# Expert rows by store in token order and gather, in place of scatter: the first of two expert layers in a fused layer kernel

**Profile.** How to read it: one execution, slowest core, us unless ns; L and a number is a source line. 1 busy time by engine, 2 the same in 40 slices (tenths; PEclk the granted TensorE clock), 3 DMA queues, 4 the chain that set the end, 5 groups by cost and what they waited for, 6 DMA issues and landing times.

```text
span 746.3 us, 15933 instructions
## 1 busy us (share of the span) xinstructions
PE 681.7 (91%) x5450; PEld 534.4 (72%) x5450; DVE 525.4 (70%) x1416; ACT 526.0 (70%) x1598; POOL 372.4 (50%) x253
## 2 busy tenths in 40 slices
PE   5881986899999999999999999999999999996793
PEld 3840964777777877777777777777877877774493
DVE  6871524777788788788878787887788786873351
ACT  2660323888888888888888898788888888881231
POOL 4676441544454464647445654645474455543243
PEclk9575999899999999999999999999999999999797
DMA  9972250000000010010001000100000000000230
GB/s 253 336 224 66 68 160 25 14 2 15 1 2 1 2 58 2 1 30 31 1 2 45 8 1 1 39 1 1 16 10 1 1 18 5 1 2 18 75 86 25
DMA packets 37662, 30.76 MB, mean 41 GB/s; under 512 B 4138, under 2 KB 34557, under 8 KB 37584
## 3 DMA queue, kind: packets, MB, share of 16 engines
q1 hardware_dynamic: 32192, 23.14, 10.7%
q0 software_dynamic: 4096, 5.94, 2.3%
q10 hardware_dynamic: 1296, 0.69, 0.3%
HBM read 15.40 MB, written 18.97 MB: 46 GB/s over the span
## 4 chain that ended last, share of the span: by engine, by line
PE 78%; POOL 5%; DVE 5%; issue 5%; DMA 4%; ACT 2%; POOLq 0%; DVEq 0%; SPq 0%; ACTq 0%
PE Z L1127 16%; PE PT L1105 15%; PE SC L1091 13%; PE SC L1074 6%; PE SC L1075 4%; PE SC L1076 4%; POOL disp L352 3%; PE PJ L1138 2%; PE SC L1113 2%; PE PJ L1140 2%; PE PJ L1139 2%; PE SC L1115 2%; PE SC L1114 2%; PE PJ L413 1%; ACT shared L729 1%
## 5 line engine op out<-in xcount | busy, mean ns | idle before, releaser
L621 POOL TENSOR_TENSOR shared<-shared,rsum 128x1024 f32<-128x1024 f32 x128 | 239.9, 1895 | 213.8 <-DVE rsum L914 213.7
L729 ACT ACTIVATE shared<-SC,nbias 128x256 f32<-128x256 f32 x512 | 235.0, 482 | 67.1 <-DVE nbias L905 67.1
L905 DVE TENSOR_REDUCE nbias<-SC 128x2 f32<-128x512 f32 x256 | 160.3, 684 | 10.6 <-PE SC L1091 8.5
L1105 PEld LDWEIGHTS PT<-ident,shared 128*128 128x128 f32 x1024 | 119.2, 141 | 21.0 <-issue 5.6
L1105 PE MATMUL PT<-ident,shared 128*128 128x128 f32 x1024 | 133.8, 274 | 0.0
L729 ACT ACTIVATION_READ_ACCUMULATOR shared<-SC,nbias 128x1 f32 x512 | 109.3, 213 | 0.0
L921 DVE COPY X<-PT 128x512 f32<-128x512 f32 x128 | 87.4, 683 | 7.5 <-PE PT L1105 7.5
L739 ACT ACTIVATE X<-PT 128x512 f32<-128x512 f32 x128 | 82.0, 641 | 15.1 <-PE PT L1105 15.1
L1091 PE MATMUL SC<-kTh,qTh 64*128 64x256 f32 x512 | 79.4, 306 | 2.2 <-DVE kTl L900 2.0
L914 DVE RECIPROCAL rsum<-sums 128x4 f32<-128x4 f32 x128 | 22.7, 177 | 72.8 <-ACT shared L729 72.8
L1091 PE MATMUL SC<-kTh,qTl 64*128 64x256 f32 x512 | 72.7, 280 | 0.0
(11 more groups left out here) (163 smaller groups left out, 1391.7 us busy)
## 6 DMA issues: line engine op xcount, KB each, us to landing
disp<-empty SPq DMA_DIRECT2D x8, 516.0 KB, 7.1
wqk<-disp SPq DMA_DIRECT2D x12, 258.0 KB, 2.8
X<-in_x_dram SPq DMA_DIRECT2D x4, 512.0 KB, 7.4
ewo<-in_wo_dram SPq DMA_DIRECT2D x8, 256.0 KB, 6.8
x_dram<-shared SPq DMA_DIRECT2D x4, 512.0 KB, 5.6
X<-in_wi_dram SPq DMA_DIRECT2D x8, 256.0 KB, 6.1
shared<-x_dram SPq DMA_DIRECT2D x8, 256.0 KB, 2.9
out_dram<-r_row SPq DMA_DIRECT2D x8, 256.0 KB, 2.3
```

The source lines that it names most:

```text
L621: nc.gpsimd.tensor_tensor(v, v, bc(rsum[q][:], SEQ), ALU.mult).then_inc(prob_ready, 1)
L729: ins = nc.scalar.activation(prob[u % 4][:, h, c, :], SC[u % 2][h][:, c * SEQ:(c + 1) * SEQ], ACT.Exp, bias=nbias[u % 4][:, k:k + 1], accu ...
L905: nc.vector.tensor_reduce(nbias[u % 4][:, 2 * h:2 * h + 2], SC[u % 2][h][:].rearrange("p (c k) -> p c k", c=2), AX.X, ALU.max, negate=True ...
L1105: ins = nc.tensor.transpose(PT[h][:, j * SEQ + c * P:j * SEQ + (c + 1) * P], prob[u % 4][:, h, c, j * P:(j + 1) * P], ident[:])
```

**Old kernel.**

| what | before |
|---|---|
| median of three runs | 749.81 us (749.25 to 750.61) |
| the profiled execution's own time | 748.07 us |
| its span | 746.3 us |
| busy: TensorE, VectorE, ScalarE, GpSimd | 91%, 70%, 70%, 50% |
| DMA, GB/s in the first six slices of 18.7 us | 253, 336, 224, 66, 68, 160 |
| loads and stores of `disp<-empty` | 8 of 516 KB, median 7.1 us to landing |
| the chain that ended last | TensorE 78%, GpSimd 5%, VectorE 5%, issue 5%, DMA 4% |

**Task.**

```python
logits = tokens @ gate_weight.T
top1 = argmax(logits); onehot = one_hot(top1, 8)
rank = sum((cumsum(onehot) - onehot) * onehot)
keep = rank < 256
dispatch[top1, rank] = tokens * keep
expert_out = einsum(gelu(einsum(dispatch, wi)), wo)
out = residual + weight * keep * expert_out[top1, rank]

x = x + 0.5 * ffn(layernorm(x))
x = x + attention(layernorm(x))          # residual on layernorm(x)
x = x + 0.5 * ffn(layernorm(x))
```

**Patch.** In the first FFN, the rows (now 257 floats, without the token number) are stored in token order to `rows_dram` with plain DMAs, four in all. VectorE and GpSimd compare a row of slot numbers with each token's rank, which gives a one-hot matrix `at_rank` of tokens by ranks; TensorE multiplies it with the one-hot experts times the token's tile number and times its place in the tile, and sums over all tiles. The result is the row number of each slot, or zero for an empty one. GpSimd gathers each expert's rows from `rows_dram` by it, and scatters the results by the same numbers. `disp` is one table, used by the second FFN only, and is emptied after the first two loads of attention. `eres` has four buffers in place of two. The weights of the experts are loaded group by group, and their splits and those of the attention weights move between the experts.

```diff
+        def hot_ranks(eng, engine, g, tiles, done):
+            eng.wait_ge(rank_set, g + 1)
+            if g:
+                eng.wait_ge(map_ps, g)
+            for j in tiles:
+                ins = engine.tensor_scalar(at_rank[:, j, :], slots[:], rt[0]("rank", g)[:, j:j + 1], None, ALU.is_equal)
+            ins.then_inc(done, 1)
+
+        def token_pieces(pool, g):
+            hot, t = rt[0]("hot", g), slice(g * GT, (g + 1) * GT)
...
+            nc.gpsimd.tensor_tensor(pieces[g % 2][:, :, :, 0], hot[:], bc(tile1[:, t], NE), ALU.mult)
+            nc.gpsimd.tensor_scalar(pieces[g % 2][:, :, :, 1], hot[:], tokid[:, 0:1], None, ALU.mult) \
+                .then_inc(pieces_set, 1)
...
+        def pool_gather(pool, e):
+            if e >= 4:
+                pool.wait_ge(eres_ready, 2 * (e - 3))
+            for c in range(2):
+                nc.gpsimd.indirect_dma_start(
+                    out=ein[e % 4][:, c, 0:ROWG], out_offset=None, in_=rows_dram[:, :],
+                    in_offset=bass.IndirectOffsetOnAxis(row_at[:, c, e:e + 1], 0), bounds_check=NT * P - 1,
+                    oob_is_err=False).then_inc(rows_in[e % 4], 16)
...
 # SyncE
-            empty_slots(0)
...
+            rowst = rows_dram.rearrange("(t p) r -> p t r", p=P)
             for g in range(NG):
+                sp.wait_ge(R[0]["tok_done"], g + 1)
                 sp.wait_ge(R[0]["x_done"], g + 1)
+                for e in range(2 * g, 2 * g + 2):
+                    sp.dma_start(ewi[e], wi[e]).then_inc(ew_in[e], 16)
+                sp.wait_ge(weight_set, g + 1)
+                sp.dma_start(rowst[:, g * GT:(g + 1) * GT, :], rt[0]("row", g)[:, :, 0:ROWG]) \
+                    .then_inc(rows_stored[g], 16)
                 sp.dma_start(x1t[:, g * GT:(g + 1) * GT, :], rt[0]("row", g)[:, :, ROW_RES:ROW_RES + D]) \
-                    .then_inc(R[0]["stored"], 16)
+                    .then_inc(x1_stored[g], 16)
...
-            sp_experts(sp, 0)
-            empty_slots(1)
-            for par in range(2):
-                sp.wait_ge(eres_out[par], 16 * NE)
+            for q in range(ERING):
+                sp.wait_ge(eres_out[q], 32 * NE // ERING)
...
             load_x1(0, 0)
             load_x1(1, 1)
+            sp.wait_ge(empty_in_done, 16)
+            for q in range(SLOTS // P // 4):
+                sp.dma_start(disp[q * 4 * P:(q + 1) * 4 * P, :].rearrange("(r p) d -> p r d", p=P), empty[:]) \
+                    .then_inc(disp_emptied, 16)
...
 # GpSimd
-            for g in range(NG):
-                route_rstd(pool, 0, g)
-            pool.wait_ge(disp_emptied[0], 16 * (SLOTS // P // 4))
-            for g in range(NG):
-                scatter(g)
+            route_rstd(pool, 0, 0)
+            route_rstd(pool, 0, 1)
+            pool.wait_ge(slots_ready, 1)
+            route_rstd(pool, 0, 2)
+            hot_tiles(0)
+            route_rstd(pool, 0, 3)
+            hot_tiles(1)
             pool.wait_ge(wv_hi, 1)
             nc.gpsimd.tensor_tensor(wvl[:], wv[:], wvh[:].bitcast(F32), ALU.subtract).then_inc(wv_lo, 1)
-            pool.wait_ge(R[0]["stored"], 16 * NG)
+            pool.wait_ge(rows_stored[1], 16)
+            pool.wait_ge(x1_stored[1], 16)
+            nc.gpsimd.memset(shared[1][:], 0.0).then_inc(ein_zeroed, 1)
+            hot_tiles(2)
+            hot_tiles(3)
...
+            for g in range(NG):
+                pool.wait_ge(rows_stored[g], 16)
+            for e in range(4):
+                pool_gather(pool, e)
+            for g in range(NG):
+                pool.wait_ge(x1_stored[g], 16)
             for e in range(NE):
                 pool_expert_out(pool, e, x1_dram[:, :])
-            pool.wait_ge(disp_emptied[1], 16 * (SLOTS // P // 4))
+                if e + 4 < NE:
+                    pool_gather(pool, e + 4)
+            pool.wait_ge(disp_emptied, 16 * (SLOTS // P // 4))
...
 # TensorE
+            def token_map(g):
+                pe.wait_ge(pieces_set, g + 1)
+                pe.wait_ge(hots_dve, g + 1)
+                pe.wait_ge(hots_pool, g + 1)
+                for j in range(GT):
+                    for c in range(2):
+                        ins = nc.tensor.matmul(MAPS[c][:, 0:2 * NE],
+                                               at_rank[:, j, c * P:(c + 1) * P],
+                                               pieces[g % 2][:, j, :, :].rearrange("p e k -> p (e k)"),
+                                               start=g == 0 and j == 0, stop=g == NG - 1 and j == GT - 1)
+                ins.then_inc(map_ps, 1)
...
             for g in range(NG):
                 logits(g)
                 if g + 1 < NG:
                     transposes(g + 1)
                 ranks(g)
+                if g:
+                    token_map(g - 1)
+            token_map(NG - 1)
...
             keep_busy(WAIT_ROWS[0], Z, some_weights)
             experts(0, lambda E: pe_expert_in(pe, E), lambda E: pe_expert_up(pe, E), lambda E: pe_expert_down(pe, E))
```

More of the change, by code:

```diff
@@ L28 @@
 BT = TOK // P
+ERING = 4
 EPS = 1e-5
@@ L36, with macaron_kernel @@
 NV = NSB * NS
-ROW_RES, ROW_ID, ROW_WT, ROW = D, 2 * D, 2 * D + 1, 2 * D + 2
+ROW_RES, ROW_WT, ROW_ID, ROW = D, 2 * D, 2 * D + 1, 2 * D + 2
+ROWG = 2 * D + 1
+POOL_HOTS = 3
 WAIT_X, WAIT_ROWS, WAIT_X1, WAIT_NORM = 5, (11, 8), 10, 3
 NOTOK = 2 * NT * P
-def macaron_kernel(nc, x, w_q, w_k, w_v, w_o, gate, gamma, beta, wi, wo, ident_in, before_in, ebase_in, rev_in,
-                   tokid_in, empty_in, out):
+def macaron_kernel(nc, x, w_q, w_k, w_v, w_o, gate, gamma, beta, wi, wo, ident_in, before_in, rev_in,
+                   tokid_in, empty_in, slots_in, tile1_in, out):
     ctx = ExitStack()
@@ L100, in __init__ @@
                 small = ("amul", "lmax",
[L101 to L102 removed]
+                         "cmax", "rank", "over", "den", "rden", "half", "d1")
+                wide = ("dlt", "exl", "cand", "rk", "rsel")
                 self.tiles = {k: [sb(f"r{f}_{k}{q}", [P, n]) for q in range(ring)] for k in small}
@@ L123, in macaron_kernel @@
         tokid = sb("tokid", [P, NT])
+        tile1 = sb("tile1", [P, NT])
+        slots = sb("slots", [P, CAP], BF16)
+        slots_f = shared[NG - 1][:, 0:CAP]
+        at_rank = sb("at_rank", [P, GT, CAP], BF16)
+        pieces = [sb(f"pieces{i}", [P, GT, NE, 2], BF16) for i in range(2)]
+        slot_map = sb("slot_map", [P, 2, NE, 2])
+        no_token = sb("no_token", [P, 2, NE])
+        row_no = sb("row_no", [P, 2, NE])
+        row_at = sb("row_at", [P, 2, NE], I32)
         empty = sb("empty", [P, 4, ROW])
@@ L130, in macaron_kernel @@
         ewo = [sb(f"ewo{e}", [P, NI, D]) for e in range(NE)]
-        ein = [wqk[:, i * 2 * ROW:(i + 1) * 2 * ROW].rearrange("p (c r) -> p c r", c=2) for i in range(3)] + \
-            [sb("ein3", [P, 2, ROW])]
-        einT = wqk[:, 6 * ROW:6 * ROW + CAP]
+        ein = [shared[1][:, i * 2 * ROW:(i + 1) * 2 * ROW].rearrange("p (c r) -> p c r", c=2) for i in range(4)]
+        einT = shared[2][:, NI * CAP:(NI + 1) * CAP]
         eTh = [sb(f"eTh{i}", [P, CAP], F32R) for i in range(2)]
@@ L137, in macaron_kernel @@
         ehT = [shared[2 + i][:, 0:NI * CAP].rearrange("p (i c) -> p i c", i=NI) for i in range(2)]
-        eid = [sb(f"eid{i}", [P, 2], I32) for i in range(2)]
-        eres = [sb(f"eres{i}", [P, 2, D]) for i in range(2)]
+        eid = [sb(f"eid{i}", [P, 2], I32) for i in range(ERING)]
+        eres = [shared[0][:, i * 2 * D:(i + 1) * 2 * D].rearrange("p (c d) -> p c d", c=2) for i in range(ERING)]
         c_st = sb("c_st", [P, BT, 6])
@@ L173, in macaron_kernel @@
         Z = ctx.enter_context(nc.psum_tensor("Z", [P, 512], F32))
-        disp = [nc.dram_tensor(f"disp{f}", [SLOTS, ROW], F32, kind="Internal").ap() for f in range(2)]
+        disp = nc.dram_tensor("disp", [SLOTS, ROW], F32, kind="Internal").ap()
+        rows_dram = nc.dram_tensor("rows_dram", [NT * P, ROWG], F32, kind="Internal").ap()
         x1_dram = nc.dram_tensor("x1_dram", [NT * P, D], F32, kind="Internal").ap()
@@ L181, in macaron_kernel @@
         before_ready, empty_in_done = sem("before_ready"), sem("empty_in_done")
-        disp_emptied = [sem(f"disp_emptied{f}") for f in range(2)]
+        disp_emptied = sem("disp_emptied")
+        rows_in = [sem(f"rows_in{i}") for i in range(4)]
+        rows_stored = [sem(f"rows_stored{g}") for g in range(NG)]
+        x1_stored = [sem(f"x1_stored{g}") for g in range(NG)]
+        weight_set, slots_ready, rank_steps, rank_set = [sem(k) for k in ("weight_set", "slots_ready", "rank_steps",
+                                                                         "rank_set")]
+        hots_dve, hots_pool, pieces_set, map_ps = [sem(k) for k in ("hots_dve", "hots_pool", "pieces_set", "map_ps")]
+        map_read, map_steps, row_at_ready, ein_zeroed = [sem(k) for k in ("map_read", "map_steps", "row_at_ready",
+                                                                          "ein_zeroed")]
```

(152 more changed lines are left out.)

55 lines of the change are left out of this document (24 added, 31 removed).

**Estimate beforehand.** The prediction took GpSimd, with 32 scatters 1.28 us apart, to bound the kernel between routing and the first experts. Landing 6 us earlier and emptying costing 6.3 us summed to no change: 749.8 us, range 742 to 757.

**Effect.** The kernel now needs 0.69% more time.

| | before | after |
|---|---|---|
| median | 749.53 us (749.07 to 750.61, 4 runs) | 755.04 us (753.47 to 755.91, 4 runs) |
| profiled execution: time, span | 748.07 us, 746.3 us | 753.47 us, 751.3 us |
| busy: TensorE, VectorE, ScalarE, GpSimd | 91%, 70%, 70%, 50% | 91%, 70%, 70%, 50% |
| DMA, GB/s in the first seven slices | 253, 336, 224, 66, 68, 160, 25 | 283, 269, 279, 70, 62, 54, 113 |

The ratio of after to before is 1.0069, with a 95% interval of 1.0048 to 1.0090: the kernel became 5 us slower. The busy shares do not show it. The slices of the DMA show what moved: the load of the sixth slice (93 to 112 us before) now stands in the seventh (113 to 131 us after), and it is the emptying of the slot table.

The account below looks back on a forecast made before the run.

Parts of the forecast that it names:

- experts about 12.5 us earlier: Between routing and first experts: 16 gathers replace 32 scatters, first rows land before the filler ends, experts start 12.5 us earlier.
- The filler starts at about 48 and ends at about 59: TensorE before the experts: last compares, map and its reading take 4 us after 44.27, then the filler runs 11.2 us.
- The last store's landing at about 104: End of the experts' stage in the first FFN: last store lands at about 104 against 110.3, 6 us earlier.
- The cycle of four issues, landing and one TensorE step: Experts 4 to 7: issues 5.1 us, landing 2.1, step 3.4; 10.6 us for two experts, about 2 us lost for each.
- The emptying costs 6.3 us: Between last store's landing and attention's first normalisation: GpSimd waits for the slots' emptying, 10.7 us against 4.4, costing 6.3 us.
- The slow stores at the old tail fall away: End of the experts' stage: slow stores that collided with the emptying disappear, a gain given no size of its own.
- The attention loop stays as it was: Attention after the first normalisation: the loop is unchanged, with no gain or loss.
- The prediction's path to slower: Before the experts: GpSimd's compares and row stores finish late, first gather at 52 or later, 755 us; slower had chance 0.4.

**Why the prediction was wrong.**

The prediction was no change, 749.8 us: experts about 12.5 us earlier, their stage and its stores slower so that 6 us remain, and 6.3 us lost to the emptying. Measured were 755.0 us, slower by 0.69%. The terms it named are the ones that moved. Two of them, both on the gaining side, were too good by 3 us each, and both errors pointed the same way.

**The main cause of the loss.** The changed kernel starts its experts 9.8 us earlier, and loses 9.3 us in their stage and 6.6 us between the last store and attention. The 6.6 us are GpSimd's wait for the emptying of the slot table, a table that is not needed until the second FFN's first scatter. With that wait alone moved to just ahead of that scatter, the kernel took 746.6 us, 0.5% less than before the change, and the step from landing to normalisation was again 4.4 us. Of the 9.3 us, 7.5 are the cycle of the four buffers for gathered rows: an expert's buffer is free only when its result is there, and its refill stands in GpSimd's queue behind the stores of results. With eight buffers alone the last store landed 7.5 us earlier and the kernel took 747.6 us; what is left of the loss fits the length of GpSimd's queue. With both edits the kernel took 739.2 us, 1.4% less than before the change.

**The filler starts at about 48 and ends at about 59.** Wrong by 3 us. The filler is a fixed number of matmuls without use that TensorE runs until rows arrive. It started at 50.8, and the first expert at 62.0. The prediction took 44.27, the old start of the filler, for the time of the last ranks and put 4 us behind it, for which it shows no row. The last ranks were done at 46.0, 2.4 us later than in the old kernel (43.6), and from there to the filler it took 4.8 us. GpSimd's three compares of the last group alone took 3.4 us of these, where VectorE's five took 1.3. With one compare per group on GpSimd in place of three, the filler started 1.7 us earlier and the first expert 1.2. The late ranks come from the new work of the earlier groups: by the traces 0.8 and 0.7 us behind VectorE's compares, and 0.9 us behind map matmuls on TensorE. No run tested that split.

**The last store's landing at about 104.** Wrong by 5.8 us, of which 3.0 are the late start. The cycle of four issues, landing and one TensorE step was told as 10.6 us for two experts; the trace shows 12.8 (TensorE went on with gathered rows at 76.68 and again at 89.50). What failed is the term for TensorE's step: after a wait it is no longer 3.4 us. TensorE waited 4.4 and 3.7 us, its granted clock fell from 1.00 to means of 0.61 and 0.57, that is mostly the lower of its two levels, 1.2 in place of 2.4 GHz, and the two steps took 5.7 and 6.1 us. The two waits thus cost 8.2 us and 4.9 more of slow steps, 13.1 where about 8 were forecast. With eight buffers TensorE waited for no gathered row, and the clock stayed at 1.00. The Trainium skill ("TensorE: Matmul & The Clock Gate", Part 1) describes a gate that halves the clock of an idle array to 1.2 GHz; the granted clock here agrees.

The same clock gave something back that the prediction leaves out. The old kernel began its experts after 16.3 us without work, at a clock of 0.50 and then 0.61; the changed one began them straight behind the filler, at 1.00, and was 2.1 us faster to its fourth expert. The 13.1 us, less these 2.1 and the 2.0 of the old slow stores, make 9.0 of the 9.3 us measured.

**The emptying costs 6.3 us.** Right: 11.0 us from landing to normalisation where 10.7 was worked out, against 4.4 before.

**The slow stores at the old tail fall away.** Right in kind and small: the old kernel with its emptying moved behind the experts took 36.5 us from first expert to landing in place of 38.5.

**The attention loop stays as it was.** Right: 631.6 and 630.5 us from the first normalisation to the end.

The prediction's path to slower named 755 us, which is the time measured, but that agreement is partly luck. It had late compares and row stores, and a first gather at 52 or later. The compares were late, and the first gather was issued at 54.6, when the last group's rows had landed, 3 us after the slot numbers were ready. But TensorE's filler ran until 61.8, past the landing of the first two gathers, so that the late rows did not set the first expert; and the slow steps after the waits are not in that path. Whether a shorter filler would start the experts sooner was not tested.

**What to carry to other kernels.**

Count what an engine has to issue behind the point that a change moves forward, not only ahead of it: here 32 indirect transfers went off the path, and 8 of the 16 new ones came to lie between the results of a ring of buffers, where each costs 1.3 us and the landing on top. Draw the cycle of such a ring as a whole (result, queue ahead, landing, next step), put the engine's clock after a wait into it (a step of 3.4 us took 5.7 and 6.1 here), and try a deeper ring or another order in the queue. A wait placed where the work is issued, and not where it is needed, can cost as much as the whole gain: 6.6 us here for a table first used two batches later.

**What the runs showed of the hardware.**

GpSimd needed about 1.0 us for one compare of 128x256 bf16 numbers with a scalar per partition, VectorE 0.26 us (1.29 us for five): four times as long. The Trainium skill ("GPSIMD Engine Reference", section 4.1, Engine selection) calls operations of one input roughly line-rate on GpSimd, and those of two inputs about twice as slow as on VectorE; for this one the measurement differs, and decides.

VectorE was slower while GpSimd cleared a tile. Five compares took 2.58 us beside a clear of 128x2064 floats and 1.29 us beside GpSimd's own compares, and a cast of 128x256 numbers took 2.2 and 2.6 us in the two kernels with eight buffers, beside the clears, and 0.29 us without them. No run took a clear away from its place to test this.

A gather of 128 rows of 1,028 bytes costs GpSimd as much as a scatter, 1.3 us with its issue, and landed in 2.8 us in the median, where the stores of 128 rows of 512 bytes took 2.3 us. And 2.1 MB of stores issued right behind two loads of 256 KB hardly delayed them: the two loads took 3.0 us in the median with the wait moved and 3.2 us with the wait in place, against 2.9 us in the kernel before, where no stores followed.
